# Projection biases folded into centred weights on PE and VectorE, output bias added by GpSimd

## What was changed

The weights of gates, queries, keys and values are loaded together at chunk 4. PE makes, ahead of chunks 8, 10, 12 and 14, for each of the four 128x512 blocks, minus the column mean of gamma times the weights, plus the bias over 128, by two matmuls into a bank; VectorE adds gamma times the weights to it, in place, ahead of chunks 11, 13, 15 and 17. The normalised rows have mean zero, so with 1.0 added to them their product with these weights is the product with gamma and the bias in it. The matmuls and operands for these biases go; GpSimd adds the output bias to the reloaded rows.

```diff
+WEIGHTS_AT = 4
+FOLD_PS_AT = (8, 10, 12, 14)
+FOLD_AT = (11, 13, 15, 17)
...
 # the issuing engine, loop over chunks n
-                if n == NCH:
-                    sp.dma_start(wa_sb[:], w_a).then_inc(wa_in, 16)
-                if n == NCH + 2:
-                    sp.dma_start(wqkv_sb[:, 2 * INNER:3 * INNER], w_qkv[:, 2 * INNER:3 * INNER]).then_inc(wv_in, 16)
-                if n == NCH + 1:
-                    sp.dma_start(wqkv_sb[:, 0:2 * INNER], w_qkv[:, 0:2 * INNER]).then_inc(wqk_in, 16)
+                if n == WEIGHTS_AT:
+                    sp.dma_start(wa_sb[:], w_a).then_inc(weights_in, 16)
+                    sp.dma_start(wqkv_sb[:], w_qkv).then_inc(weights_in, 16)
...
 # GpSimd, for each half, behind the reload of the rows
+                pool.wait_ge(small_in, 16 * 4)
+                pool.wait_ge(res_in, 16 * (half + 1))
+                nc.gpsimd.tensor_tensor(rows[:, half * NU:(half + 1) * NU, 0:D], rows[:, half * NU:(half + 1) * NU, 0:D],
+                                        bo_bc[:].rearrange("p (a d) -> p a d", a=1).broadcast_to([P, NU, D]), ALU.add)\
+                    .then_inc(res_biased, 1)
...
 # ScalarE
-                nc.scalar.activation(xnT[:], norm_bank(half), ACT.Copy, scale=gamma_sb[:, 0:1]).then_inc(xnT_done, 1)
+                nc.scalar.activation(xnT[:], norm_bank(half), ACT.Identity, bias=1.0).then_inc(xnT_done, 1)
-                    nc.scalar.activation(kraw[:, i % 2, :], bank[2], ACT.Identity, bias=bk_sb[:, hp:hp + 1])\
-                        .then_inc(k_raw, 1)
+                    nc.scalar.activation(kraw[:, i % 2, :], bank[2], ACT.Copy).then_inc(k_raw, 1)
-                    nc.scalar.activation(gl[:, hp, :], bank[4 + hp], ACT.Exp, scale=-1.0,
-                                         bias=nba_sb[:, hp:hp + 1]).then_inc(gate_exp, 1)
+                    nc.scalar.activation(gl[:, hp, :], bank[4 + hp], ACT.Exp, scale=-1.0).then_inc(gate_exp, 1)
...
 # VectorE
-            def bias_parts(step):
...
+                nc.vector.tensor_scalar(gamma_mean[:], mean_w[:], gamma_sb, -1.0, ALU.mult, ALU.mult).then_inc(const_dve, 1)
+            def fold(m):
+                w = projection_weights(m)
+                dve.wait_ge(fold_ps, m + 1)
+                nc.vector.scalar_tensor_tensor(w, w, gamma_sb, bank[4 + m], ALU.mult, ALU.add).then_inc(folded, 1)
             for n in range(NCH):
                 if n == 3:
                     constants()
-                if 6 <= n < 10:
-                    bias_parts(n - 6)
+                if n in FOLD_AT:
+                    fold(FOLD_AT.index(n))
...
-                    nc.vector.scalar_tensor_tensor(qs[:, i % 2, :], query_bank(half, hp), bq_sb[:, hp:hp + 1], gl[:, hp, :],
-                                                   ALU.add, ALU.mult).then_inc(q_done, 1)
+                    nc.vector.tensor_tensor(qs[:, i % 2, :], query_bank(half, hp), gl[:, hp, :], ALU.mult).then_inc(q_done, 1)
...
 # PE
+            def fold(m):
+                if m == 0:
+                    pe.wait_ge(const_dve, 1)
+                    pe.wait_ge(weights_in, 32)
+                w = wa_sb[:] if m == 0 else wqkv_sb[:, (m - 1) * INNER:m * INNER]
+                nc.tensor.matmul(bank[4 + m], gamma_mean[:], w, start=True, stop=False)
+                nc.tensor.matmul(bank[4 + m], mean_w[0:1, :], b_all_sb[0:1, m * INNER:(m + 1) * INNER], start=False, stop=True)\
+                    .then_inc(fold_ps, 1)
             for n in range(NCH):
+                if n in FOLD_PS_AT:
+                    fold(FOLD_PS_AT.index(n))
                 multiply_chunk(n)
...
 # output projection: no bias matmul
-                    nc.tensor.matmul(bank[2][:].rearrange("p (u d) -> p u d", u=NU), sel0[:],
-                                     bias_b[:, BO].rearrange("p (a d) -> p a d", a=1).broadcast_to([3 * NX, NU, D]),
-                                     start=True, stop=False)
...
 # values, half 1: no bias matmuls (half 0 likewise)
-                        for s in range(2):
-                            c = (1 - s) * GQ
-                            mm = nc.tensor.matmul(o[c:c + GQ, :], sel0[:, 0:GQ], bias_b[:, BV], start=False, stop=True,
-                                                  tile_position=(0, c))
```

More of the change, by code:

```diff
@@ L65 @@
 ZERO_AT = (NCH + 3, NCH + 6, NCH + 9, NCH + 12)
-NCONST = 15
+NCONST = 14
 NO_TOKEN = 4096
@@ L82, with build @@
 NBIAS = INNER + D
-def build(nc, x_t, w_main, w_rest, m_main, m_rest, gamma, w_qkv, bq, bk, b_v, w_a, ba, w_out, b_out,
-          w_s, b_s, w1b1, w2, b2, out):
+def build(nc, x_t, w_main, w_rest, m_main, m_rest, per_dim, w_qkv, b_all, w_a, w_out, b_out,
+          b_s, w1b1, w2, b2, out):
     ctx = ExitStack()
@@ L107, in build @@
         wout_sb = sb("wout_sb", [P, HP, D])
[L108 to L113, removed]
+        per_dim_sb = sb("per_dim_sb", [P, 1 + NX])
+        gamma_sb = per_dim_sb[:, 0:1]
+        ws_sb = per_dim_sb[:, 1:1 + NX]
+        gamma_mean = sb("gamma_mean", [P, P])
+        b_all_sb = sb("b_all_sb", [1, 4 * INNER])
+        bo_bc = sb("bo_bc", [P, D])
         bs_bc = sb("bs_bc", [P, NX])
@@ L117, in build @@
         mean_w = sb("mean_w", [P, P])
-        sel0 = sb("sel0", [3 * NX, P], BF16)
         ones_bf = sb("ones_bf", [P, P], BF16)
@@ L138, in build @@
         pidx8 = sb("pidx8", [P, 1], I32)
-        pmod = sb("pmod", [P, 1], I32)
-        pmod_f = sb("pmod_f", [P, 1])
         tok = sb("tok", [P, 1], I32)
-        part = sb("part", [P, 4])
         zero_rows = sb("zero_rows", [P, ZERO_TILES, ROW])
@@ L188, in build @@
         owner_i = sb("owner_i", [P, TILES], I32)
[L191 to L194, removed]
         b2_bc = sb("b2_bc", [P, NX * D])
@@ L219, in build @@
         small_in = sem("small_in")
[L220 to L224, removed]
+        weights_in = sem("weights_in")
+        fold_ps = sem("fold_ps")
+        folded = sem("folded")
         wout_in = sem("wout_in")
@@ L229, in build @@
         res_in = sem("res_in")
+        res_biased = sem("res_biased")
         zeroed = sem("zeroed")
@@ L498, in _ @@
                                     pattern=[[1, NX], [-1, NX]], channel_multiplier=0).then_inc(const_pool, 1)
[L500 to L504, removed]
             link(nc.gpsimd.memset(zero_rows[:], 0.0))
@@ L540, in _ @@
         def _(act):
-            for dst, src in ((gamma_sb[:], gamma), (bq_sb[:], bq), (bk_sb[:], bk), (ba_sb[:], ba), (ws_sb[:], w_s),
-                             (bs_bc[:], b_s.broadcast_to([P, NX]))):
+            for dst, src in ((per_dim_sb[:], per_dim), (bs_bc[:], b_s.broadcast_to([P, NX])), (b_all_sb[:], b_all),
+                             (bo_bc[:], b_out.broadcast_to([P, D]))):
                 act.dma_start(dst, src).then_inc(small_in, 16)
-            act.dma_start(bias_f[:, BV], b_v.broadcast_to([3 * NX, INNER])).then_inc(bias_in, 16)
-            act.dma_start(bias_f[:, BO], b_out.broadcast_to([3 * NX, D])).then_inc(bias_in, 16)
             act.preload_act_table_set("natural_log_exp_and_others")
-            act.wait_ge(small_in, 16 * 6)
-            act.wait_ge(const_dve, 1)
             count = [0]
@@ L608, in gate_sum @@
                     if half == 0 and hp == 0:
-                        act.wait_ge(bias_done, 1)
                         act.wait_ge(vv_zeroed, 1)
-                    nc.scalar.activation(gl[:, hp, :], bank[4 + hp], ACT.Exp, scale=-1.0,
-                                         bias=nba_sb[:, hp:hp + 1]).then_inc(gate_exp, 1)
+                    nc.scalar.activation(gl[:, hp, :], bank[4 + hp], ACT.Exp, scale=-1.0).then_inc(gate_exp, 1)
                 for hp in range(HP):
@@ L718, in constants @@
                 link(nc.vector.tensor_single_scalar(pidx8[:], pidx[:], -EH, ALU.bitwise_and))
-                link(nc.vector.tensor_single_scalar(pmod[:], pidx[:], NX - 1, ALU.bitwise_and))
-                link(nc.vector.tensor_copy(pmod_f[:], pmod[:]))
                 link(nc.vector.tensor_tensor(tok[:], pidx[:], pidx8[:], ALU.add))
@@ L725, in constants, with projection_weights @@
                     link(nc.vector.tensor_single_scalar(row_token[:, t, :], tok[:], u * UB * E + half * EH, ALU.add))
[L726 to L730, removed]
-            def bias_parts(step):
[L734 to L747, removed]
+                dve.wait_ge(small_in, 16 * 4)
+                nc.vector.tensor_scalar(gamma_mean[:], mean_w[:], gamma_sb, -1.0, ALU.mult, ALU.mult).then_inc(const_dve, 1)
+            def projection_weights(m):
+                return wa_sb[:] if m == 0 else wqkv_sb[:, (m - 1) * INNER:m * INNER]
+            def fold(m):
+                w = projection_weights(m)
+                dve.wait_ge(fold_ps, m + 1)
+                nc.vector.scalar_tensor_tensor(w, w, gamma_sb, bank[4 + m], ALU.mult, ALU.add).then_inc(folded, 1)
             nc.vector.memset(maskt[0:KREM, GT, :], 1.0).then_inc(ones_in, 1)
@@ L753, in _ @@
                     constants()
-                if 6 <= n < 10:
```

(45 more changed lines are left out.)

## The program it belongs to

```python
h = einsum('bg,egp->bep', x, weight * mask[None]) + bias      # x 64x5000, weight 16x5000x128
# attention: heads = 8, dim_head = 64, inner = 512
x  = layernorm(h)
x  = x / max(norm(x), 1e-12) * 128**0.5 * gamma
q, k, v = split(x @ w_qkv + b_qkv)                             # w_qkv 128x1536
q  = q * 64**-0.5
a  = sigmoid(x @ w_a + b_a)                                    # w_a 128x512
a_cum = exp(cumsum(log(clip(a, 1e-10, 1)), axis=tokens))
q, k = q * a_cum, k / max(a_cum, 1e-8)
out = where(causal, q @ k.T, 0) @ v
h  = h + out @ w_out + b_out
# mixture of 8 experts, one expert per token
y  = gelu(layernorm(h) @ W1[e] + b1[e]) @ W2[e] + b2[e]
h  = h + y * prob_max
```

## Baseline

| | before |
|---|---|
| median of 3 runs | 224.27 us |
| profiled execution, its own time | 224.21 us |
| span of that execution | 222.2 us |
| PE busy | 184.5 us (83%) |
| VectorE (DVE) busy | 172.8 us (78%) |
| ScalarE (ACT) busy | 61.2 us (28%) |
| GpSimd (POOL) busy | 42.7 us (19%) |
| share of the chain that ended last, DVE / PE / DMA | 41% / 29% / 11% |
| masking of chunks, L695, 39 calls | 85.3 us, 2228 ns each |
| DMA, whole span | 57.28 MB, mean 258 GB/s |

### Its profile

The page is one execution under the profiler, slowest core; times in us unless marked ns, Lnnn a source line. Parts: engine busy times, 40 slices in busy tenths (PEclk is TensorE's granted clock), DMA queues, the critical chain, the costliest instruction groups (busy, mean ns, idle before and its releaser), DMA issues.

```text
span 222.2 us, 3924 instructions
## 1 busy us (share of the span) xinstructions
PE 184.5 (83%) x1462; PEld 92.1 (41%) x1465; DVE 172.8 (78%) x281; ACT 61.2 (28%) x141; POOL 42.7 (19%) x69
## 2 busy tenths in 40 slices
PE   0079368778989999999999998999997698999970
PEld 0011021112222433344543236326786345999960
DVE  0447869999999999999999948695874774788740
ACT  1000000000001438821210003689421303677740
POOL 7980000000000210000000002100006240466651
PEclk9999995899999999999999999999999579999995
DMA  6899999999999999999999708930001013320000
GB/s 166 307 402 425 418 423 420 423 422 419 420 394 414 403 417 404 401 419 420 417 379 414 329 0 300 425 128 3 3 7 37 12 49 77 76 69 26 15 26 0
DMA packets 13006, 57.28 MB, mean 258 GB/s; under 512 B 2656, under 2 KB 5378, under 8 KB 7740
## 3 DMA queue, kind: packets, MB, share of 16 engines
q1 hardware_dynamic: 10964, 54.85, 62.2%
q0 software_dynamic: 1088, 2.12, 2.8%
q10 hardware_dynamic: 936, 0.08, 0.3%
HBM read 52.47 MB, written 5.02 MB: 259 GB/s over the span
## 4 chain that ended last, share of the span: by engine, by line
DVE 41%; PE 29%; DMA 11%; issue 10%; SPq 4%; POOL 2%; ACT 1%; DVEq 0%; POOLq 0%
DVE ring L695 27%; DMA ring<-in_w_main 9%; PE bank L1288 6%; PE bank L1298 6%; PE bank L1093 2%; DVE cum L868 2%; PE bank L1156 2%; PE bank L1172 2%; PE bank L1042 2%; DVE att L905 2%; PE bank L1139 2%; PE bank L1201 2%; PE bank L1179 2%; PE bank L1221 1%; SPq L395 1%
## 5 line engine op out<-in xcount | busy, mean ns | idle before, releaser
L1042 PE MATMUL bank<-ring,xT 128*64 128x512 f32 (+1 forms) x320 | 81.6, 643 | 25.0 <-DVE ring L695 13.8
L695 DVE TENSOR_TENSOR ring<-ring,maskt 128x2048 f32<-128x2048 f32 (+1 forms) x39 | 85.3, 2228 | 9.4 <-DMA ring<-in_w_main 9.3
L1042 PEld LDWEIGHTS bank<-ring,xT 128*64 128x64 f32 (+1 forms) x320 | 20.9, 143 | 77.9 <-DVE ring L695 34.9
L566 ACT ACTIVATE hraw<-bank 128x512 f32<-128x512 f32 x2 | 1.2, 597 | 83.1 <-DVE stats L699 83.1
L522 POOL DMA_DIRECT2D h_rows<-hraw x4 | 2.4, 608 | 110.9 <-ACT hraw L566 110.9
L532 POOL DMA_INDIRECT out_tower<-kraw,ks x15 | 17.2, 1144 | 19.8 <-DVE kraw L1010 11.4
L658 ACT ACTIVATE cum<-bank,att 128x128 f32<-128x128 f32 x60 | 17.1, 368 | 8.1 <-PE bank L1288 8.1
L1288 PE MATMUL bank<-gl,att 128*128 128x128 f32 x120 | 16.1, 278 | 0.7 <-ACT gl L648 0.6
L1288 PEld LDWEIGHTS bank<-gl,att 128*128 128x128 f32 x120 | 14.6, 192 | 1.3 <-ACT gl L648 1.1
L515 POOL DMA_INDIRECT sorted_rows<-rows,slot_i x8 | 7.8, 971 | 28.9 <-DVE slot_i L781 27.0
L1050 PE MATMUL bank<-restart,ones_bf 128*128 128x512 bf16 x39 | 11.3, 448 | 0.4 <-issue 0.4
(11 more groups left out here) (158 smaller groups left out, 219.4 us busy)
## 6 DMA issues: line engine op xcount, KB each, us to landing
ring<-in_w_main SPq DMA_DIRECT2D x38, 1024.0 KB, 12.2
sorted_rows<-zero_rows SPq DMA_DIRECT2D x4, 726.0 KB, 16.5
ring<-in_w1b SPq DMA_DIRECT2D x1, 2064.0 KB, 8.0
ring<-in_w SPq DMA_DIRECT2D x1, 2048.0 KB, 12.8
maskt<-in_m_main SPq DMA_DIRECT2D x3, 512.0 KB, 13.8
xT<-in_x_t SPq DMA_DIRECT2D x1, 1248.0 KB
ring<-in_w_main SPq DMA_DIRECT2D x2, 512.0 KB
ks<-sorted_rows SPq DMA_DIRECT2D x15, 66.0 KB, 1.8
```

What stands on the lines that cost most here:

```text
L695: nc.vector.tensor_tensor(v[:, r:r + step], v[:, r:r + step], m, ALU.mult).then_inc(masked, 1)
L1042: mm = nc.tensor.matmul(sums(half)[s * B:(s + 1) * B, :], xT[0:k, t, :], v[0:k, i, s * NU:(s + 1) * NU, :], start=(t == GT - 1), stop=(t = ...
```

## Forecast, written ahead of the run

Up to about 128 us the DMA queues and VectorE were taken to share the limit. 224.3 + 1.7 (late half 0) - 0.25 (shorter query products) - 1.1 (tail) + 0.4 (GpSimd) = 225.0 us, range 223.3 to 226.5.

## Measured

Run time went up by 1.7%.

The changed kernel takes 228.38 us, the median of 4 runs (227.74 to 228.84), against 224.12 us for the kernel before in the same runs: a ratio of 1.0168, 95% interval 1.0136 to 1.0201. It is slower by 4.3 us, where 225.0 us (at most 226.5) had been forecast.

A forecast was written before the change was run, and what follows sets the result against it.

The forecast's parts named there:

- a late start of the stream: Second half: VectorE is nearly gapless again, so a late start there is carried to the end of the stream.
- the delay at the end of half 0: End of the first half: masking through chunk 20 ends near 71.9 us instead of 70.2, 1.7 us late.
- GpSimd's additions: Output bias on GpSimd: nothing critical waits for them, but they run beside a full VectorE; 0.4 us allowed.
- the early megabyte: Ahead of chunk 5: 1.05 MB of projection weights makes every chunk from 5 on land about 2.5 us later.
- The strongest way to the other side: Second half: same bytes, VectorE catches up, stream ends unchanged, only tail savings stay: 223.1 us; chance of faster 0.2.
- The sum for VectorE: After chunk 10 lands near 44.8 us: ten maskings 22.1, four folds about 0.66 each, subtraction 0.1, chunk 20 2.3.
- the folds on PE: First half: about 7 us of folds in all fit into PE's waits for VectorE by chunk 19.
- the work taken off VectorE: Ahead of chunks 6 to 9: about 5 us of bias work goes, but the queue sets the pace to chunk 10.
- The savings behind the stream: Tail: bias matmuls go and ScalarE copies get shorter, about 1.1 us together.
- the value bias matmuls: Four of 0.33 us among the values: hardly 0.3 of 1.3 us comes through, since scores need the scaled query.

## Review

### Why the prediction was too low

The direction was right: slower, because VectorE carries a late start of the stream to its end. Two terms of the sum were too small, the delay at the end of half 0 (1.7 us) and GpSimd's additions (0.4 us), and the forecast of 225.0 us (range 223.3 to 226.5) missed the measured 228.38 us: a rise of 4.3 us against a forecast rise of 0.7. Half 0 is the first twenty chunks of the weights' stream, half 1 the other twenty; VectorE masks each chunk and PE multiplies it.

**The main cause, the early megabyte.** The prediction said that loading 1.05 MB of weights ahead of chunk 5 makes each later chunk land 2.5 us later, of which VectorE, rid of its bias parts, would carry 1.7 us past half 0. With these loads moved in the old kernel and nothing else, both halves ended 2.3 us later (2.6 us counted from chunk 4), and the kernel took 226.56 us against 223.93: 2.6 us of the 4.3. In the changed kernel without the folds, moving the loads back behind chunk 20 took 2.4 us away again by the medians (226.60 to 224.17 us), though the two profiles show 1.9 us at the end of half 0 and only 1.0 from half 1 on. The mechanism was right. The strongest way to the other side, that VectorE catches up since the bytes are the same, fell for the change as it was made: the queue did get slack (285 to 393 GB/s from 101 to 129 us, 329 to 420 before), but VectorE had none in either half. It holds in part only where VectorE has neither bias parts nor folds to do.

**The step that failed: the end of half 0.** Half 0 was to end near 71.9 us, 1.7 us late; it ended at 73.21 us, 3.07 us late. The sum for VectorE was nearly right: in the changed kernel without GpSimd's additions, where no chunk came late, VectorE had masked the last chunk that it takes before the sums at 72.38 us, and some 0.5 us of that is a start of the stream that was late at chunk 4 already (25.91 against 25.39 us) and stood in no term. What failed is the claim that the folds on PE fit into its waits for VectorE by chunk 19, which put them at nothing. They take 8.4 us, not 7; before the change PE waited only some 0.3 us per chunk there; with the folds it has no idle time from the first one on and finished chunk 19 at 73.16 us. In the kernel without the additions VectorE, done at 72.38 us, waited 0.79 us for PE and read the sums at 73.17 us. Without folds half 0 ended at 72.14 us, and the kernel took 226.60 us, 1.8 us less. In the profile of the changed kernel itself chunk 12 also landed about a microsecond behind the pace (51.32 us), so that VectorE was done no earlier than PE; a kernel with the late loads had such a chunk too, and why is open.

**The mis-sized term: GpSimd's additions.** They were given 0.4 us as running beside a full VectorE, with nothing critical waiting for them. Leaving them out of the changed kernel gave 226.73 us, 1.65 us less by the medians (1.5 us if each is taken against the kernel before in its own runs). Each lengthens one VectorE instruction by about 0.9 us, from 0.69 to 1.58 us, and VectorE is on the critical path at both places. That they were off the path was read from who waits for the addition; what counts is whom the addition holds up.

**What held.** That the work taken off VectorE (5 us of bias parts) gives little when the queue sets the pace: with all added work gone and the loads late again, VectorE waited for the queue before each of the last seven chunks, and the stream ended at 131.8 us against 130.6 before, 0.75 us of it from a later start at chunk 4. The savings behind the stream were forecast at 1.1 us. From reading the sums of half 1 to the first logits they are 0.6 us (28.36 us without the additions, 28.98 before); from these sums to the end of the span two kernels without the additions took 88.3 and 87.6 us against 88.8, that is 0.5 and 1.2 us less. So the forecast was about the right size; the two kernels differ too much to say more. The prediction also said that the value bias matmuls (1.3 us) would bring hardly 0.3 us, because the scores need a scaled query that comes no sooner: without them and without the additions PE waits 0.74 us there, which takes more than half of the 1.3 back; with an addition that holds up the cap ahead of the query it waits 1.64 us.

The pieces, built up in the changed kernel: with all that it adds left out it took 223.08 us, with the additions 224.17, with the early loads too 226.60, with the folds too 228.38. That is 1.1, 2.4 and 1.8 us on a kernel some 1.0 us under the 224.12 us of before. Taken each against the kernel before in its own runs, whose median differed by up to 0.8 us between sets of runs, the steps are 1.9, 2.4 and 1.6 us, on a kernel 1.65 us faster. By either count the early loads are the largest piece; which of the other two is larger stays open. What makes the start slower wasn't tried, and the 0.6 us by which the profiled execution of the changed kernel is faster than the median isn't explained.

### What to carry to other kernels

A transfer put into a stream at a point where the engine behind it still waits for each piece cost its full length at once here (2.6 us for 1.05 MB at 420 GB/s), and the slack that it leaves later is worth something only if the engine that consumes the stream has gaps there: check that engine's idle time in the stretch where the bytes are missing, not the sum of bytes. Work put on GpSimd isn't free when VectorE is full: look at which VectorE instruction it will run beside, and put it beside one that reads PSUM (which cost nothing here) or where VectorE waits anyway. For work put into waits of an engine, count each period: spare time per chunk (0.3 us here) times the chunks left must cover it (8.4 us here) before the point where that engine's result is read.

### What the runs showed of the hardware

- GpSimd and VectorE held each other up. A GpSimd addition of 128x512 f32 took 1.54 to 1.66 us where no scan was running on VectorE, 1.84 to 1.96 us where one had 0.8 to 0.9 us left, and 3.11 us where one had 2.0 us left; in all four of these meetings with a scan it ended 1.06 or 1.07 us after the scan. The VectorE instruction on SBUF that started while an addition ran was longer by 0.9 to 1.1 us, whatever its form: a tensor-scalar (0.69 to 1.58 us), a scan (2.29 to 3.24) or a masking (2.28 to 3.37). Scaled queries and masked scores, which read PSUM, were not longer. Read together, this looks like turns: all but about the first 0.5 us of an addition excludes such an instruction, and the one that comes second waits for the first. That is a reading of the timelines and was not tested by itself. The Trainium skill, GPSIMD Engine Reference, section 1 (Specifications), says that GpSimd's SBUF interfaces are shared with VectorE, with contention for instructions in a two-port mode or with two SBUF inputs. The scan and the masking, with two SBUF inputs and longer, and the scaled query, with one SBUF input and not longer, agree with it. The tensor-scalar has one SBUF input and was longer; it would agree if it runs in such a mode, and the trace does not show the mode.
- An f32 matmul of 512 columns with one row of weights took as long as one with 128 rows: 1.12 us for its two parts in both cases, so adding a bias row by PE cost as much here as a full product.
- The start of the stream was slower in every kernel with the changed set of small loads, those of the biases and of the other small operands that ScalarE issues (four instead of eight; the output bias is now copied to all 128 partitions). The first 5.6 us had 116 to 122 GB/s against 166 and 173 with the old set, and the masking of chunk 4 began at 25.70 to 26.14 us against 25.04 and 25.39. Whether one of these loads does it wasn't tried.
